# Attention contexts carried token-wise through TensorE, or channel-wise through memory

### Which function is being tuned?

```python
q, k, v = (split_heads(x @ W + b) for W, b in ((Wq, bq), (Wk, bk), (Wv, bv)))   # 16 heads of 16
scores = einsum("bhqd,bhkd->bhqk", q, k) / 4 + slopes[:, None, None] * key_position
ctx = einsum("bhqk,bhkd->bhqd", softmax(scores), v)
x = layernorm(x + ctx.reshape(B, S, 256) @ Wo + bo)
h = gelu(x @ W1[7] + b1[7])
x = layernorm(x + (h @ W2[7] + b2[7]) * softmax(x @ Wr.T)[:, 7:8])
```

### What was edited?

The fills "ct" and "cb" are gone, and with them the token-wise division. After each kept group, the queue of SP stores `ctx_t` (128x512) to memory and loads it back twice: the context rows of four heads into 64 partitions of `ctx_rows`, the four sums into `sums`, which has heads in partitions. VectorE inverts `sums` in four parts of 128 columns; SP stores the inverses and loads them with each row repeated in 16 partitions (`inv_wide`); GpSimd multiplies; ScalarE makes `ct_hi` in one copy of 128x1024, VectorE `ct_lo` in two parts. The remaining uses and other steps have new places in the slot. `KEPT` goes from 6 to 2.

```diff
-USES = ((3, "v", 0), (7, "ct", 0), (11, "v", 1), (15, "nm", 1), (19, "proj", 0), (23, "ct", 1), (27, "proj", 1), (31, "ct", 2),
-        (35, "nm", 0), (39, "ct", 3), (43, "proj", 2), (47, "cb", 0), (51, "cb", 1), (55, "wo", 0), (59, "wo", 1), (63, "proj", 3))
+USES = ((3, "v", 0), (11, "v", 1), (15, "nm", 1), (19, "proj", 0), (27, "proj", 1), (35, "proj", 2), (39, "nm", 0),
+        (43, "proj", 3), (51, "wo", 0), (59, "wo", 1))
...
-SPLIT_AT = {13: 0, 14: 1}
-
-LN_AT = {58: 0, 61: 1}
-NORM_AT = {6: 0, 9: 1}
-KEPT = 6
+SPLIT_AT = {11: 0, 14: 1}
+
+INVERT_AT = {8: 0, 10: 1, 18: 2, 22: 3}
+CTX_HIGH_AT = 37
+CTX_LOW_AT = {40: 0, 46: 1}
+LN_AT = {54: 0, 62: 1}
+
+NORM_AT = {5: 0, 7: 1}
+KEPT = 2
+MOVES = 2 * 16
 
 PRESENT = {"proj": (-2, 13), "v": (-1, 14), ("nm", 0): (-1, 14), ("nm", 1): (0, 15),
-           "ct": (1, 16), "cb": (1, 16), "wo": (1, 16)}
+           "wo": (1, 16)}
...
@@ -127,8 +132,11 @@
         m_parts = [sb(f"m_parts{f}", [8, 2, SEQ], F32R) for f in range(CH)]
         probs = sb("probs", [P, 8, SEQ])
         ctx_t = sb("ctx_t", [P, KEPT, SEQ])
-        inv = sb("inv", [P, TILES, HEADS])
-        ctx_tok = sb("ctx_tok", [P, TILES, DIM])
+
+        ctx_rows = sb("ctx_rows", [P, CH, SEQ])
+        sums = sb("sums", [HEADS, SEQ])
+        inv = sb("inv", [HEADS, SEQ])
+        inv_wide = sb("inv_wide", [P, CH, SEQ])
         ct_hi = sb("ct_hi", [P, CH, SEQ], F32R)
         ct_lo = sb("ct_lo", [P, CH, SEQ], F32R)
         x_res = sb("x_res", [P, TILES, DIM])
@@ -166,7 +174,13 @@
         part_high = sem("part_high")
         ct_high = sem("ct_high")
         nm_high = sem("nm_high")
-        w_part = sem("w_part")
+        ct_low = sem("ct_low")
+        ctx_moved = [sem(f"ctx_moved{i}") for i in range(KEPT)]
+        ctx_saved = sem("ctx_saved")
+        inv_done = sem("inv_done")
+        inv_saved = sem("inv_saved")
+        inv_landed = sem("inv_landed")
+        ctx_scaled = sem("ctx_scaled")
         saved = [[sem(f"{n}{f}_saved") for f in range(CH)] for n in "qk"]
         landed = [sem(f"landed{f}") for f in range(CH)]
         max_full = sem("max_full")
@@ -191,7 +205,7 @@
         weights = [io[f"L0_attn_W{n}"].rearrange("(c p) n -> p c n", p=P) for n in "qkvo"]
 
         w_raw = [probs[:, i, :].rearrange("p (c n) -> p c n", c=CH) for i in range(4)]
-        bv_cols = ctx_tok[:, 0, :].rearrange("p (c m) -> p c m", c=CH)
+        bv_cols = inv_wide[:, 0, 0:DIM].rearrange("p (c m) -> p c m", c=CH)
 
         block = ctx.enter_context(nc.Block())
 
@@ -271,21 +285,42 @@
                         sync.dma_start(qs[e][row:row + 1, 4 * f:4 * f + 4, :].bitcast(F32),
                                        m_parts[f][4 * odd:4 * odd + 4, part:part + 1, :].bitcast(F32)).then_inc(m_landed[f], 16)
 
+            def move(b, g):
+
+                sync.wait_ge(ctx_kept, b * GROUPS + g + 1)
+
+                wait(sync, ct_low, b * 2)
+                sync.dma_start(ctx_dram[g].rearrange("j r n -> (j r) n"), ctx_t[:, g % KEPT, :]).then_inc(ctx_saved, 16)
+                sync.wait_ge(ctx_saved, (b * GROUPS + g) * 16 + 16)
+                row = 4 * g * HEAD_DIM % P
+                sync.dma_start(ctx_rows[row:row + 4 * HEAD_DIM, g // 2, :], ctx_dram[g, :, 0:HEAD_DIM]).then_inc(ctx_moved[g % KEPT], 16)
+                sync.dma_start(sums[4 * g:4 * g + 4, :], ctx_dram[g, :, HEAD_DIM]).then_inc(ctx_moved[g % KEPT], 16)
+
+            def widen(b):
+                sync.wait_ge(inv_done, b * 4 + 4)
+                sync.dma_start(inv_dram, inv[:]).then_inc(inv_saved, 16)
+                sync.wait_ge(inv_saved, b * 16 + 16)
+                for c in range(CH):
+                    sync.dma_start(inv_wide[:, c, :], inv_dram[8 * c:8 * c + 8].rearrange("h (a n) -> h a n", a=1).to_broadcast([8, HEAD_DIM, SEQ])
+                                   ).then_inc(inv_landed, 16)
+
             def slot(s, e):
                 if has_w(s):
 
                     if s > 1:
                         sync.wait_ge(side_read, used(s - 1, "wo", 1))
                     sync.dma_start(x_res[:], x_view[s - 1]).then_inc(xres_in, 16)
+                    move(s - 1, GROUPS - 1)
                 if has_m(s):
 
-                    save(s - 1, 1, 1)
                     wait(sync, exp_full, s * STEPS)
                     load(s + 1, 1 - e, 1)
                 if has_w(s - 1):
 
                     sync.wait_ge(ln_done, s * 2 - 2)
                     sync.dma_start(y_view[s - 2], normed[:]).then_inc(y_saved, 16)
+                if has_w(s):
+                    widen(s - 1)
                 if has_e(s):
                     maxima(s, e, 1)
                 if has_a(s):
@@ -293,14 +328,23 @@
                     if s + 3 < BATCH:
                         sync.dma_start(xt[:], xt_view[s + 3]).then_inc(x_in, 16)
                     save(s, 0, 0)
+                if has_e(s):
+                    move(s, 0)
+                if has_a(s):
                     save(s, 0, 1)
+                if has_e(s):
+                    move(s, 1)
+                if has_a(s):
+
+                    wait(sync, exp_full, s * STEPS + STEPS // 2)
+                    load(s + 2, e, 0)
                 if has_m(s):
                     maxima(s, 1 - e, 0)
+                if has_e(s):
+                    move(s, 2)
                 if has_a(s):
-
-                    wait(sync, exp_full, s * STEPS + STEPS // 2)
-                    load(s + 2, e, 0)
                     save(s, 1, 0)
+                    save(s, 1, 1)
 
             slots(sync, slot)
             sync.wait_ge(y_saved, BATCH * 16)
@@ -370,16 +414,8 @@
                         t = slice((2 * i + h) * P, (2 * i + h + 1) * P)
                         last = three_products(ps_side[:, h * DIM:(h + 1) * DIM], [
                             (xt_hi[:, c, t], xt_lo[:, c, t], w_hi[:, 2, c], w_lo[:, 2, c]) for c in range(CH)])
-                if kind == "ct":
-                    if i == 0:
-
-                        pe.wait_ge(ctx_kept, s * GROUPS)
-                    for g in range(GROUPS):
-                        last = nc.tensor.transpose(ps_side[:, g * P:(g + 1) * P], ctx_t[:, ((s - 1) * GROUPS + g) % KEPT, i * P:(i + 1) * P], ident[:])
-                if kind == "cb":
-                    for t in range(TILES):
-                        last = nc.tensor.transpose(ps_side[:, t * P:(t + 1) * P], ctx_tok[:, t, i * P:(i + 1) * P], ident[:])
                 if kind == "wo":
+                    pe.wait_ge(ct_low, s * 2)
                     for h in range(2):
                         t = slice((2 * i + h) * P, (2 * i + h + 1) * P)
                         last = three_products(ps_side[:, h * DIM:(h + 1) * DIM], [
@@ -437,9 +473,15 @@
             def keep_context(b, s, g):
                 act.wait_ge(pv_done, b * 16 + 4 * g + 4)
 
-                if g == 2 and has_w(s):
-                    act.wait_ge(side_full, used(s, "ct", 3))
-                nc.scalar.activation(ctx_t[:, (b * GROUPS + g) % KEPT, :], ps_pv[:], ACT.Copy).then_inc(ctx_kept, 1)
+                wait(act, ctx_moved[g % KEPT], (b * GROUPS + g) // KEPT * MOVES)
+                nc.scalar.activation(ctx_t[:, g % KEPT, :], ps_pv[:], ACT.Copy).then_inc(ctx_kept, 1)
+
+            def context_high(s):
+                act.wait_ge(ctx_scaled, s)
+
+                if s > 1:
+                    act.wait_ge(side_full, used(s - 1, "wo", 1))
+                nc.scalar.activation(ct_hi[:], ctx_rows[:], ACT.Copy).then_inc(ct_high, 1)
 
             def input_high(i, s):
                 if i == 0:
...
@@ -481,8 +521,10 @@
                     if u == 2 and has_w(s):
                         keep_context(s - 1, s, GROUPS - 1)
                     for kind, i in uses_at(s, u):
-                        if kind in ("proj", "v", "nm", "cb"):
+                        if kind in ("proj", "v", "nm"):
                             read(kind, i, s, e)
+                    if u == CTX_HIGH_AT and has_w(s):
+                        context_high(s)
                     if u in SPLIT_AT and has_a(s):
                         input_high(SPLIT_AT[u], s)
 
@@ -522,19 +564,6 @@
                     dve.wait_ge(part_high, s * 4 + 8 + i + 1)
                     nc.vector.scalar_tensor_tensor(out=parts[k][:, 1, f, :], in0=ps_side[:], scalar=b_qk[:, k, f:f + 1],
                                                    in1=parts[k][:, 0, f, :].bitcast(F32), op0=ALU.add, op1=ALU.subtract).then_inc(side_read, 1)
-                if kind == "ct":
-                    w = s - 1
-                    dve.wait_ge(side_full, used(s, kind, i))
-                    rows = ps_side[:].rearrange("p (h d) -> p h d", d=32)
-                    nc.vector.reciprocal(inv[:, i, :].rearrange("p (h a) -> p h a", a=1), rows[:, :, HEAD_DIM:HEAD_DIM + 1]).then_inc(w_part, 1)
-                    dve.wait_ge(w_part, w * 4 + i + 1)
-                    nc.vector.tensor_tensor(
-                        ctx_tok[:, i, :].rearrange("p (h d) -> p h d", d=HEAD_DIM), rows[:, :, 0:HEAD_DIM],
```

(50 more changed lines are left out.)

### What did one profiled run look like?

How to read it: one execution, slowest core, us unless ns; L and a number is a source line. 1 busy time by engine, 2 the same in 40 slices (tenths; PEclk the granted TensorE clock), 3 DMA queues, 4 the chain that set the end, 5 groups by cost and what they waited for, 6 DMA issues and landing times. The chain is left out here.

```text
span 1503.6 us, 23475 instructions
## 1 busy us (share of the span) xinstructions
PE 1377.8 (92%) x8455; PEld 821.0 (55%) x8455; DVE 1079.3 (72%) x1685; ACT 835.5 (56%) x1490; POOL 166.1 (11%) x151
## 2 busy tenths in 40 slices
PE   3688999999999999999999999988399999999997
PEld 1343443444444444434444444423389999999997
DVE  3678888888888888888888888822356565656565
ACT  1137767767767777676677676755143333433341
POOL 0000000000000000000000000000032222222222
PEclk9569999999999999999999999967599999999999
DMA  6564466555645745666466447000402121212120
GB/s 139 118 113 114 99 115 115 124 109 114 130 91 127 139 101 128 112 113 131 103 116 126 96 114 139 4 30 29 143 17 85 42 84 42 84 42 84 42 84 29
DMA packets 101860, 141.54 MB, mean 94 GB/s; under 512 B 11352, under 2 KB 55912, under 8 KB 101736
## 3 DMA queue, kind: packets, MB, share of 16 engines
q1 hardware_dynamic: 101776, 140.44, 42.5%
HBM read 89.01 MB, written 50.46 MB: 93 GB/s over the span
## 5 line engine op out<-in xcount | busy, mean ns | idle before, releaser
L516 DVE TENSOR_REDUCE mx<-ps_max 128x2 f32<-128x1024 f32 x512 | 617.0, 1219 | 131.6 <-PE ps_max L353 129.7
L435 ACT ACTIVATE probs<-ps_exp 128x512 f32<-128x512 f32 x1024 | 563.4, 595 | 214.0 <-PE ps_exp L330 213.4
L330 PE MATMUL ps_exp<-qs,ks 52*128 52x512 f32 x1024 | 400.5, 468 | 22.0 <-ACT probs L435 21.8
L353 PE MATMUL ps_max<-ks,qs 50*128 50x512 f32 x1024 | 374.4, 466 | 20.4 <-DVE mx L516 11.7
L330 PEld LDWEIGHTS ps_exp<-qs,ks 52*128 52x128 f32 x1024 | 163.4, 188 | 331.5 <-ACT probs L435 294.1
L340 PE MATMUL ps_pv<-probs,vals 128*32 128x512 f32 x2048 | 280.6, 621 | 0.9 <-ACT probs L435 0.9
L871 ACT ACTIVATE act_out<-ps,b 128x512 f32<-128x512 f32 x128 | 88.1, 688 | 182.9 <-PE ps L813 182.0
L353 PEld LDWEIGHTS ps_max<-ks,qs 50*128 50x128 f32 x1024 | 149.4, 192 | 34.1 <-DVE mx L516 21.2
L831 PE MATMUL ps<-w_hi,h_hi 128*128 128x256 f32 x512 | 148.1, 289 | 1.2 <-issue 1.1
L831 PE MATMUL ps<-w_lo,h_hi 128*128 128x256 f32 x512 | 144.3, 282 | 0.0
L831 PE MATMUL ps<-w_hi,h_lo 128*128 128x256 f32 x512 | 144.1, 281 | 0.0
(11 more groups left out here) (98 smaller groups left out, 1749.4 us busy)
## 6 DMA issues: line engine op xcount, KB each, us to landing
qs<-q_parts_dram SPq DMA_DIRECT2D x192, 128.0 KB, 4.2
ks<-k_parts_dram SPq DMA_DIRECT2D x192, 128.0 KB, 6.9
q_parts_dram<-q_parts SPq DMA_DIRECT2D x64, 256.0 KB, 6.6
k_parts_dram<-k_parts SPq DMA_DIRECT2D x64, 256.0 KB, 2.0
rows_to_turn<-attn_out SPq DMA_DIRECT2D x18, 512.0 KB, 4.7
xt<-in_inputs_turned SPq DMA_DIRECT2D x16, 512.0 KB, 4.1
x_res<-in_L_attn_inputs SPq DMA_DIRECT2D x16, 512.0 KB, 3.9
attn_out<-normed SPq DMA_DIRECT2D x16, 512.0 KB, 6.0
```

Of the source, the lines that this page charges most:

```text
L330: nc.tensor.matmul(ps_exp[u % 2][:], ks[e][low:low + ROWS_EXP, c, kt * P:(kt + 1) * P], qs[e][low:low + ROWS_EXP, c, :], start=True, stop= ...
L353: last = nc.tensor.matmul(ps_max[n % 2][:, odd, :], qs[e][low:low + ROWS_MAX, c, qt * P:(qt + 1) * P], ks[e][low:low + ROWS_MAX, c, :], st ...
L435: nc.scalar.activation(probs[:, u % 8, :], ps_exp[u % 2][:], ACT.Exp).then_inc(exp_done, 1)
L516: nc.vector.tensor_reduce(mx[:, c // 4, qt, :].rearrange("p (o c) -> p o c", o=2)[:, :, c % 4:c % 4 + 1], ps_max[n % 2][:], AX_X, ALU.max) ...
```

### What were the times without the change?

| what | value |
|---|---|
| time, median of 3 runs | 1498.55 us (1496.3 to 1500.42) |
| the profiled execution | 1505.39 us, span 1503.6 us, mean granted clock 0.949 |
| PE, DVE, ACT, POOL busy over the span | 92%, 72%, 56%, 11% |
| 563 to 982 us (419 us): PE, DVE, ACT busy | 400.55, 358.85, 299.13 us |
| the same stretch, DMA share, GB/s | 0.53, 107 |
| row maximum on DVE (L516) | 1219 ns, 32 in a batch |
| exponential on ACT (L435) | 595 ns, 64 in a batch |
| reciprocal `inv` of 128x16 from PSUM on DVE (L529), 4 in a batch | 250 ns |
| reciprocal of 128x4 on DVE (L928) | 178 ns |
| `ctx_tok` (L531), 4 in a batch; `ct_lo` from PSUM (L537), 2 in a batch | 425 ns; 692 ns |
| `xt_lo` of 128x512 from SBUF on DVE (L555) | 675 ns |
| `ct_hi` of 128x512 on ACT (L467), 2 in a batch | 608 ns |
| POOL, sum of two 128x1024 (L611) | 2383 ns |
| load of `x_res`, 512 KB, issue to landing | 3.9 us |
| first and last start of a `ctx_t` copy | 115.9 and 1045.4 us |

### What did the forecast say?

It took TensorE, ScalarE and VectorE as chained in a steady slot, with ScalarE setting most of the transposes' time. Plus 5 us over 15 slots, plus 8 behind the last batch, less 5 returned: plus 8, 1506 us, range 1480 to 1530.

### Did it help?

The edit cost 22.5% of the run time.

The changed kernel takes 1837.26 us (1832.43 to 1844.85), the kernel before 1499.49 us beside it: ratio 1.225, interval 1.220 to 1.231. It is 338 us slower; forecast was 1506 us. One execution of the kernel before (4091.53 us) and one of the kernel with all three edits (3949.11 us) are left out of the medians.

The account below looks back on a forecast made before the run.

Parts of the forecast that it names:

- The transposes gain nearly nothing: Steady slot: most of the 24 transposes removed per batch lie in time ScalarE sets; four-step ticks 3.10 against 3.09 us.
- 1.5 were forecast before costs: Per batch: 1.5 us less, from copy ticks falling from 3.59 to 3.10 us and buffer waits of about 0.3 us going.
- VectorE's and ScalarE's extra work: In the slot: inversions about 0.95 us each, VectorE up 1 us, its ticks 1 to 3 over 4 us; ScalarE copies two of 0.6.
- the forecast's other case: Slots: transfers land in time, two maxima buffers absorb VectorE's load, slots keep 1.5 us each; about 1482 us; faster 0.31.
- The holds: Step 8's inversion waits for two dependent transfers of at least 2.0 us each; maxima behind the inverses may hold step 32.
- some 2 us: Per slot: VectorE's growth and the waits at steps 8 and 32 together; net plus 0.3 us in 15 slots, or 5 us.
- Behind the last batch: After the last batch nothing hides the trip: about 18 us against some 10 of transposes and their reads, plus 8.
- The return of 5 us: The slot without row maxima, where TensorE's clock is down, gives back 5 us.

Follow-up runs that it names:

- all three edits: Changed kernel plus second context-row buffer, maxima rows ahead of the inverses, first two inversions at steps 13 and 16: 1573.79 us.
- holds gone: Changed kernel with second context-row buffer, maxima rows earlier, first two inversions later, and new transfers cut to 64 of 512 columns: 1481.19 us, ratio 0.990.
- the length alone: Changed kernel in its own queue order, every new transfer cut to 64 of 512 columns: 1678.09 us, ratio 1.121.

### Why was the prediction wrong?

**The main cause.** Memory moves that wait were put into the one in-order queue of SP, ahead of transfers that other engines need on time. The queue stood 274.8 us in total at a wait for the single `ctx_rows` buffer and 249.6 us for its own stores to land. TensorE, ScalarE and VectorE were then held four times in a slot, for 236.8 us in all, and behind each of the four the clock was at its lower level for a while (in a steady slot a mean of 0.50 or 0.66 of full speed over the next 5 us). With only a second `ctx_rows` buffer the kernel took 1614.07 instead of 1837.26 us; with the maxima's rows issued earlier and the first inversions put later as well, 1573.79 us; with the new transfers also cut to an eighth of their columns (such a kernel leaves out most of the contexts), 1481.19 us, below the kernel before.

**The transposes gain nearly nothing: right.** The forecast was that taking them off TensorE frees time in which it waits for ScalarE anyway. In the kernel before, four steps took 3.10 us without a side product and 3.09 with four transposes; score products and exponentials wait for each other in turn, and the transposes fill TensorE's wait (0.45 us). With the holds gone a slot takes 57.4 us against 59.2: 1.8 us, where 1.5 were forecast before costs.

**VectorE's and ScalarE's extra work: right in size, wrong in effect.** An inversion of 128 columns was put at 0.95 us and takes 0.93; the copy of 1024 columns takes 1.07. But the forecast let VectorE's busy ticks slow the slot, and the 57.4 us slot has all of that work in it. That the two buffers of row maxima take it up, as the forecast's other case had it, is likely; no run shows it by itself.

**The holds: the step that failed.** The forecast named two, at step 8 (sums of the last group) and step 32 (maxima behind the inverses), and put all costs of the slot together at "some 2 us" (less the 1.5 gained that is 0.5, where its sum goes on with 0.3). The slot grew by 23.2 us. VectorE's hold alone is 57.2 us over 15 slots, 3.8 us each, and putting the inversions later took 61 us off; issuing the maxima earlier took off 52. The transfers were priced one by one at 2.0 us, the shortest row of the page, but SP stood 3.9 us on average at a group's store (249.6 / 64; from issue to landing 2.0 us at the least and 8.8 at the most), and the loads follow among a dozen others.

**What the forecast didn't see: the third wait.** It put at nothing, without a reason, what the move's wait on `ct_low` (the one `ctx_rows` buffer free again) does to the queue. A batch's first group is kept at step 18, its store may go only behind step 46, and everything after it in program order goes later still. That made the holds at steps 50 and 0, and is the largest single part: with a second buffer both are gone, and the kernel is 223 us faster.

**The clock: not in the sum.** A slot of the changed kernel takes 82.4 us. Less the hold-free slot of 57.4 and holds of 236.8 / 15 = 15.8, some 9 us are left, an estimate by subtraction for the lower clock and small waits. The rows show the level: 0.97 in the 5 us around VectorE's hold (it ends at 658 us) and 0.50 in the next 5. This agrees with the Trainium skill, TensorE: Matmul & The Clock Gate, HAM oscillation, by which idle gaps of TensorE throttle its clock in mid-kernel.

**Behind the last batch: right.** From the last kept group to the end took 458.2 us before and 467.4 after: 9.2 us more, 8 were forecast. Its two parts were both short: the way from the last copy to the end of `ct_lo` was put at some 10 and 18 us and took 12.8 and 22.0, so the difference is right partly by luck. The return of 5 us in the slot without maxima didn't come: it took 63.2 us before, 64.8 after and also without holds.

**The way to the other side** was to be 1482 us if transfers land in time and VectorE's load is absorbed (its own terms, 22.5 and 5 off and 8 on, give 1479). With order mended and transfers short, the kernel took 1481.19 us. That the totals agree is partly luck: the part behind the last batch cost only 2.0 us more there (460.2 against 458.2), not 8, and the return of 5 didn't come. The gain in the slot was about right, the price of the queue was not.

### What carries over to other kernels?

When transfers with waits are added to an in-order queue, write out the queue's program with the step at which each wait can be met, and push everything behind it to that step; then compare with the step at which each receiver needs it. One buffer whose release lies late in the slot can cost far more than the transfers. Moving work from a busy engine to memory pays only what that engine really set, here 1.8 us of 59.2 in a slot. And a transfer's price goes by the company it is issued in: a store of 256 KB held the queue for 2.0 us alone and for 9.0 behind the transfers of other stages.

### What did the runs show of the hardware?

A store of an eighth of the bytes isn't an eighth as long: `ctx_dram<-ctx_t` took 4.3 us from issue to landing (median) with 256 KB and 2.0 us with 32 KB, in the same order of the queue. What lengthens the long one seems to be mostly the company: its shortest landing was 2.0 us, its longest 8.8, and for the short one 1.4 and 6.4. The Trainium skill, DMA: Bandwidth & Descriptors, Anatomy of one DMA, puts about 2.0 us of fixed cost on a transfer issued by GpSimd; the stores of SP's queue went below that, to 1.4 us. The Trainium skill has semaphore waits happen on the issuing sequencer (same page and section); SP's silence from 679.5 to 697.4 us shows it.

Mending the order raised a price: with all transfers at full length SP waited 3.9 us for a group's store in the changed kernel and 5.2 us with the order mended, where DMA moved 133 GB/s instead of 111. The rate alone isn't it: with only the second buffer SP waited 3.8 us (243.8 / 64) at 127 GB/s. And the gains of order and of length overlap: 263 us for the order alone, 159 for the length alone, 356 for both.
